# Transposed copies of the normalized rows: DMA transposes from the stored rows in place of TensorE turns

### What is the reference?

```python
# x: (16, 2048, 1024) float32; D = 1024, E = 8 experts, H = 512, K = 2
x = x + layernorm(attn_block(layernorm(x)))     # gated state mix, then a feed-forward of width 4096
xn = layernorm(x)
scores = sigmoid(xn @ gate_W) * route_scale      # the "logits"
topk_scores, topk_idx = top_k(scores, 2)
expert_out = ...                                 # gelu(xn @ W1[e]) @ W2[e], weighted, top 2 of 8
shared = gelu(xn @ Ws1 + bs1) @ Ws2 + bs2        # the shared expert, every token
x = x + layernorm(expert_out + shared)
```

### Which lines change?

`scr_xnT`, the turn on TensorE (`turn_xn`), the copies on ScalarE (`take_xn`) and the second store (`store_xnT`) are taken out. `xnT` is now filled by a transposing DMA from the rows in `scr_xn`, issued by SyncE behind weight chunk 15 of the next block, once the four row stores of the block have landed; the shared expert's `xs` and `xsL` buffers are filled by transposing DMAs from the same rows. Block 7's `xnT` load is issued after `load_xs(3)` and ahead of the last three weight pages, and `xsL[0]`, which ScalarE's queue loaded, moves to SyncE's queue.

```diff
--- before.py
+++ after.py
@@ -123,7 +123,6 @@
     scr_h2T = scratch("scr_h2T", [NB, P, DC, FT], BF16)
     scr_mix = scratch("scr_mix", [NSEQ, T, D], F32)
     scr_xn = [scratch(f"scr_xn{s}", [T, D], BF16) for s in range(NSEQ)]
-    scr_xnT = scratch("scr_xnT", [NB, P, DC, FT], BF16)
     scr_e = scratch("scr_e", [18, P, 4096], BF16)
     scr_y = [scratch(f"scr_y{s}", [TJ * P, D], F32) for s in range(NSEQ)]
 
@@ -335,7 +334,7 @@
         x1_ready = sem("x1_ready"); rx_ready = sem("rx_ready"); xn_ready = sem("xn_ready")
         x1_out = [sem(f"x1_out{i}") for i in range(TPF)]
         xnrow_out = [sem(f"xnrow_out{i}") for i in range(TPF)]
-        xnT_acc = sem("xnT_acc"); xnT_ready = sem("xnT_ready"); xnT_out = sem("xnT_out")
+        xnT_in = sem("xnT_in")
 
         logit_acc = sem("logit_acc"); lg_ready = sem("lg_ready"); score_ready = sem("score_ready")
         picks_ready = sem("picks_ready"); gf_ready = sem("gf_ready")
@@ -372,6 +371,9 @@
 
             for i in range(TPF):
                 w.wait_ge(xnrow_out[i], 16 * b)
+
+        def xn_rows(b):
+            return scr_xn[b // NF][(b % NF) * FT:(b % NF + 1) * FT, :]
 
         def sum_bufs(i):
 
@@ -444,12 +446,14 @@
                 sp.dma_start(out=page[i][:], in_=scr_e[i]).then_inc(w1_in if i < 8 else w2_in, 16)
 
             def load_xs(b, dst):
-                w.wait_ge(xnT_out, 16 * (b + 1))
-                sp.dma_start(out=dst, in_=scr_xnT[b]).then_inc(xs_in[b % 2], 16)
-
-            def store_xnT(b):
-                w.wait_ge(xnT_ready, DC * (b + 1))
-                sp.dma_start(out=scr_xnT[b], in_=xnT[:]).then_inc(xnT_out, 16)
+                xnrows_landed(w, b + 1)
+                sp.dma_start_transpose(out=dst, in_=xn_rows(b)).then_inc(xs_in[b % 2], 16)
+
+            def load_xnT(b):
+                xnrows_landed(w, b + 1)
+                if b:
+                    w.wait_ge(logit_acc, b)
+                sp.dma_start_transpose(out=xnT[:], in_=xn_rows(b)).then_inc(xnT_in, 16)
 
             for b in range(NB):
                 if b > 0:
@@ -457,8 +461,8 @@
                 for n in range(max(b * NCH, RING), (b + 1) * NCH):
                     r = n % NCH
                     load_chunk(n)
-                    if b > 0 and r == 18:
-                        store_xnT(b - 1)
+                    if b > 0 and r == 15:
+                        load_xnT(b - 1)
                     if b == NB - 2 and r % 6 == 0:
                         load_page(r // 6)
                     if b == NB - 1:
@@ -484,11 +488,10 @@
             x1_landed(w)
             w.wait_ge(xn_ready, NT)
             w.wait_ge(x1_ready, NT)
+            load_xnT(NB - 1)
             for i in range(13, 16):
                 load_page(i)
-            store_xnT(NB - 1)
             w.wait_ge(logit_acc, NB)
-            w.wait_ge(xnT_out, 16 * NB)
             sp.dma_start(out=Ws2V[:], in_=scr_e[17].rearrange("p (c n) -> p c n", c=4)).then_inc(ws2_in, 16)
 
 
@@ -496,6 +499,7 @@
                 w.wait_ge(y_copied, 2 * (n + 1))
                 sp.dma_start(out=scr_y[n // TJ][(n % TJ) * P:(n % TJ + 1) * P, :], in_=yev[n % 2][:]).then_inc(y_st[n % 2], 16)
             w.wait_ge(h_acc, NJ)
+            load_xs(4, xsL[0][:])
             load_xs(5, xsL[1][:])
             for b in (6, 7):
                 w.wait_ge(sh1_acc, 4 * (b - 1))
@@ -828,16 +832,10 @@
                         turn_x(F + 1)
 
 
-            def turn_xn(b):
-
-                w.wait_ge(xn_ready, TPF * (b + 1))
-                w.wait_ge(z_added, 8 * (b + 1))
-                for p in range(4):
-                    turn_rows(xnr, 4 + p, p).then_inc(xnT_acc, 1)
-
             def logits(b):
                 w.wait_ge(gateW_in, 16)
-                w.wait_ge(xnT_ready, DC * (b + 1))
+                w.wait_ge(xnT_in, 16 * (b + 1))
+                w.wait_ge(z_added, 8 * (b + 1))
                 for tt in range(TPF):
                     for kc in range(DC):
                         i = pe.matmul(bank(7)[:, tt * E:(tt + 1) * E], xnT[:, kc, tt * P:(tt + 1) * P],
@@ -885,8 +883,6 @@
                     if b == 0 and fc == 3:
                         w.wait_ge(mixed_ready, 2 * NT)
                         turn_h2(NB - 1, (4, 5, 6, 7))
-                    if b > 0 and fc == 22:
-                        turn_xn(b - 1)
                     if b > 0 and fc == 31:
                         logits(b - 1)
                 if b == 0:
@@ -1015,10 +1011,8 @@
                 free(v * 2)
                 free(v)
 
-            for b in range(NF - 1):
+            for b in range(NF):
                 shared_in(b, Ws1V, xs[b % 2])
-            turn_xn(NB - 1)
-            shared_in(NF - 1, Ws1V, xs[1])
             logits(NB - 1)
             turn_in(0)
             for n in range(NJ):
@@ -1178,7 +1172,6 @@
                     w.wait_ge(varx_ready, G + 1)
                     if b:
                         w.wait_ge(xnrow_out[tt], 16 * b)
-                        w.wait_ge(xnT_acc, 4 * b)
                     v.tensor_scalar(xnr[:, tt], zb[:, tt], mvx[:, tt, 0:1], rx[:, tt:tt + 1],
                                     ALU.subtract, ALU.mult).then_inc(xn_ready, 1)
 
@@ -1467,12 +1460,6 @@
                     normed2(F * TPF + tt)
 
 
-            def take_xn(b, c):
-                w.wait_ge(xnT_acc, 4 * b + c // 2 + 1)
-                if b:
-                    w.wait_ge(xnT_out, 16 * b)
-                s.copy(xnT[:, c], bankb(4 + c // 2, c % 2)).then_inc(xnT_ready, 1)
-
             def scores(q):
                 w.wait_ge(lg_ready, NF * (q + 1))
                 if q:
@@ -1489,17 +1476,12 @@
                     s.activation(slu[fc % 2][:], bank(2 * (fc % 2)), AF.Silu).then_inc(silu_ready, 1)
                     if b == 0 and fc == 3:
                         take_h2(NB - 1, (4, 5, 6, 7))
-                    if b and 22 <= fc < 30:
-                        take_xn(b - 1, fc - 22)
                 if b == NF:
                     scores(0)
 
 
             def take_shared(b):
                 for hc in range(4):
-                    if b == NF - 1:
-                        take_xn(NB - 1, 2 * hc)
-                        take_xn(NB - 1, 2 * hc + 1)
                     w.wait_ge(sh1_acc, 4 * b + hc + 1)
                     s.activation(hsT[b % NF][:, hc, :], bank(2 + hc % 2), AF.Gelu,
                                  bias=bs1c[:, hc:hc + 1]).then_inc(hs_ready, 1)
@@ -1552,8 +1534,6 @@
                     if i >= 1:
                         applied(i - 1)
             s.dma_start(out=Ws1L[:], in_=scr_e[16].rearrange("p (c n) -> p c n", c=DC)).then_inc(ws1_in, 16)
-            w.wait_ge(xnT_out, 16 * NB)
-            s.dma_start(out=xsL[0][:], in_=scr_xnT[NF]).then_inc(xs_in[0], 16)
             take_hidden(NJ - 1)
             take_y(NJ - 2)
             take_y(NJ - 1)
```

### Where does the old version spend its time?

How to read it: one execution, slowest core, us unless ns; L and a number is a source line. 1 busy time by engine, 2 the same in 40 slices (tenths; PEclk the granted TensorE clock), 3 DMA queues, 4 the chain that set the end, 5 groups by cost and what they waited for, 6 DMA issues and landing times.

```text
span 2695.8 us, 37277 instructions; the slowest of 8 cores (2683.8 to 2695.8 us)
## 1 busy us (share of the span) xinstructions
PE 2496.4 (93%) x12906; PEld 1168.3 (43%) x12906; DVE 1053.5 (39%) x1725; ACT 784.7 (29%) x1245; POOL 439.5 (16%) x724
## 2 busy tenths in 40 slices
PE   1999999999999999999999999999998999998652
PEld 0444444444444444444444444444444455444211
DVE  2766666776121513315133251431513321443333
ACT  1455555555310111201112011020111444443221
POOL 2011111000100100101001010010112122444244
PEclk9999999999999999999999999999999999999876
DMA  9478777621964597795988969875686556888766
GB/s 181 78 120 140 140 141 133 110 71 48 254 183 172 202 249 210 233 230 205 221 236 221 229 220 234 247 251 205 234 278 234 183 178 183 243 253 220 198 170 148
DMA packets 147906, 517.85 MB, mean 192 GB/s; under 512 B 15111, under 2 KB 62855, under 8 KB 116624
## 3 DMA queue, kind: packets, MB, share of 16 engines
q1 hardware_dynamic: 57456, 327.92, 36.9%
q0 software_dynamic: 89984, 185.46, 36.1%
q10 hardware_dynamic: 288, 2.10, 0.3%
HBM read 454.97 MB, written 160.43 MB: 228 GB/s over the span
## 4 chain that ended last, share of the span: by engine, by line
PE 82%; DMA 8%; DVE 3%; issue 3%; POOL 2%; ACT 1%; SPq 1%; DVEq 0%; POOLq 0%; ACTq 0%
PE pp L882 32%; PE pp L906 16%; PE pp L824 8%; PE pp L781 7%; PE pp L985 4%; PE pp L1009 4%; PE pp L791 3%; DMA y<-yb 1%; PE pp L718 1%; PE pp L930 1%; DMA xg<-scr_xn,TOK 1%; PE pp L967 1%; PE pp L958 1%; PE pp L799 1%; DMA h2Tin<-scr_h2T 1%
## 5 line engine op out<-in xcount | busy, mean ns | idle before, releaser
L882 PE MATMUL pp<-h2Tin,ring 128*128 128x512 bf16 x4096 | 888.3, 380 | 7.5 <-DMA ring<-scr_w 6.2
L882 PEld LDWEIGHTS pp<-h2Tin,ring 128*128 128x128 bf16 x4096 | 399.5, 98 | 491.3 <-issue 10.5
L1489 ACT ACTIVATE slu<-pp 128x512 f32<-128x512 f32 x256 | 152.8, 597 | 1035.6 <-PE pp L882 1035.6
L906 PE MATMUL pp<-ring,gT 128*128 128x512 bf16 x2048 | 443.4, 379 | 0.0
L1308 DVE TENSOR_TENSOR gT<-slu,pp 128x512 bf16<-128x512 f32 x256 | 176.0, 688 | 573.1 <-PE pp L882 559.1
L906 PEld LDWEIGHTS pp<-ring,gT 128*128 128x128 bf16 x2048 | 199.3, 98 | 240.3
L1320 DVE TENSOR_TENSOR zb<-zb,pp 128x512 f32<-128x512 f32 x64 | 44.0, 688 | 374.3 <-PE pp L906 374.3
L603 POOL TENSOR_SCALAR rz<-mvz 128x1 f32<-128x1 f32 x32 | 7.0, 219 | 913.5 <-DVE mvz L1162 913.5
L985 PE MATMUL pp<-page,xgT 128*128 x624 | 154.8, 393 | 0.0
L1009 PE MATMUL pp<-page,hgT 128*128 x624 | 147.7, 380 | 3.7 <-ACT yev L1520 3.7
L781 PE MATMUL pp<-hT,WdV 128*128 128x512 bf16 x512 | 121.8, 381 | 2.6 <-ACT hT L1397 2.6
(11 more groups left out here) (197 smaller groups left out, 2534.0 us busy)
## 6 DMA issues: line engine op xcount, KB each, us to landing
ring<-scr_w SPq DMA_DIRECT2D x192, 1024.0 KB, 8.0
scr_y<-yev SPq DMA_DIRECT2D x78, 512.0 KB, 4.3
xr<-x SPq DMA_DIRECT2D x32, 512.0 KB, 7.6
scr_mix<-xr SPq DMA_DIRECT2D x32, 512.0 KB, 3.3
zb<-scr_mix POOLq DMA_DIRECT2D x32, 512.0 KB, 9.7
xb<-x POOLq DMA_DIRECT2D x32, 512.0 KB, 7.7
scr_e<-W POOLq DMA_DIRECT2D x16, 1024.0 KB, 62.5
y<-zb POOLq DMA_DIRECT2D x32, 512.0 KB, 5.9
```

The source lines that it names most:

```text
L882: i = pe.matmul(bank(2 * (fc % 2) + kind), wv[:, kc, (fc % 4) * P:(fc % 4 + 1) * P], src[:, kc, :], start=(kc == 0), stop=(kc == DC - 1))
L906: i = pe.matmul(bank(4 + tt), gT[:, 8 * q + fc, tt * P:(tt + 1) * P], wv[:, fc, :], start=(q == 0 and fc == 0), stop=(q == 3 and fc == 7))
L1489: s.activation(slu[fc % 2][:], bank(2 * (fc % 2)), AF.Silu).then_inc(silu_ready, 1)
```

### How long did it take before?

| | before |
|---|---|
| measured time, median of 3 | 2735.47 us (2719.87 to 2736.8) |
| profiled execution, span of its slowest core | 2695.8 us |
| spans of the 8 cores | 2683.8 to 2695.8 us |
| PE busy (matmul) | 2496.4 us, 93% |
| VectorE / ScalarE / GpSimd busy | 39% / 29% / 16% |
| chain that ended last: PE / DMA | 82% / 8% |
| SyncE's and ScalarE's DMA queue (q1) | 327.92 MB, 36.9% of 16 engines' span |
| GpSimd's DMA queue (q0) | 185.46 MB, 36.1% |

### What was expected?

The prediction took TensorE as the limit in the feed-forward blocks. It summed 2735 - 20 (turns removed) + 10 (boundary to the experts) to about 2726 us, with a range of 2706 to 2810.

### What happened to the run time?

The kernel now needs 4.8% more time.

The change makes the kernel slower: 2875.49 us (median of six, 2862.72 to 2975.45) against 2733.89 us before, a ratio of 1.0483 with a 95% interval of 1.0428 to 1.0537. The forecast was 2726 us with a range up to 2810.

A forecast was written before the change was run, and what follows sets the result against it.

The forecast's parts named there:

- TensorE is the limit in the blocks, so what it doesn't do is gained, as long as the weight ring stays ahead: Feed-forward blocks: 107 gate/up matmuls run in 23.26 us without a gap, so TensorE work removed there is time gained.
- A turn costs TensorE 2.90 us, seven blocks give 20 us: Feed-forward blocks: one turn of 32 transposes holds TensorE for 2.90 us; removing it in seven blocks gains 20 us.
- A transposing load takes about 12 us, by plain loads of the same tile, so it fits into the 12 to 14 us of slack: Blocks, ahead of chunk 16: taken as 12 us, under about 12 to 14 us available; no stall or a small one.
- The strongest way to the other side: the load holds the queue for 25 us: TensorE stalls some 11 us in seven blocks, 35 us at the boundary: near 2825 us; slower by over 1%, chance 0.36.
- The boundary costs 10 us: Boundary to the experts: logits at 2100, not 2092.5; weight pages queue behind, shared-expert loads on TensorE's path; 10 us lost.
- Nothing at the tail: Tail: the first load starts at the same moment as before and the others have slack, so no cost.

### Why was the prediction wrong?

The main cause: a transposing DMA shares the 16 DMA engines packet by packet with GpSimd's casts of the expert weights, which the kernel issues at the same moment in blocks 1 to 5. Its 4,096 packets of 256 B pass one for one with the casts' 1,024 B packets (551 against 550 in one stretch of 10 us), and a cast packet takes 0.21 us of an engine where a transposing one without casts takes 0.024 us. So a load that is issued in 11.3 us without casts takes 41 to 46 us with them, and its last packet passes 47 to 60 us after the issue began. It also keeps SyncE's queue for 41 to 46 us, and so holds back the weight chunks. TensorE stands still for 19 to 32 us in each of those five blocks, 131 us in all. With 7.8 us of waiting for chunks right behind the stalls, some 2 us at the lower clock after each (an estimate) and some 12 us gained, that comes to about the 135.6 us by which core 0 is late before the boundary to the experts; its whole span is 132.4 us longer. With only the casts' place changed, so that they start when the load has landed, the kernel took 2705.34 us against 2703.26 us for the kernel before on the same chip. No run has a plain load in packets as small, so how much of this belongs to transposing and how much to the packet size alone stays open.

Two rows of the kernel before on which the points below rest: a turn in the middle of a block (core 0), and GpSimd's casts (number, size, median us to landing).

```profile
1288.07 1.95 PE L718 MATMUL pp<-eye_b,xnr 128*128 128x128 bf16 x32
...
scr_e<-W POOLq DMA_DIRECT2D x16, 1024.0 KB, 62.5
```

Point by point:

- *TensorE is the limit in the blocks, so what it doesn't do is gained, as long as the weight ring stays ahead.* Right where nothing stalls: a block takes 166.6 us instead of 168.35 us. In blocks 1 to 5 the condition failed, as the ring did not stay ahead.
- *A turn costs TensorE 2.90 us, seven blocks give 20 us.* The mechanism holds, the size was off. The 2.90 us was read at the boundary to the experts, where TensorE had just waited and its granted clock was 0.63; core 0's turn there took 3.31 us at a granted clock of 0.53. In the middle of a block, at clock 1.00, the same 32 transposes take 1.78 us (from 1288.07 to 1289.85 us on core 0). The gain is 1.8 us a block, some 12 us.
- *A transposing load takes about 12 us, by plain loads of the same tile, so it fits into the 12 to 14 us of slack.* This is the step that failed: beside casts it took 41 to 46 us to issue and 47 to 60 us to its last packet. A plain load of 1 MB, a weight chunk, is 128 packets of 8 KB; the transposing one is 4,096 of 256 B, and what it costs hung on who else was in the engines. The rows to ask were those of GpSimd's queue at that moment: cast loads of 62.5 us to landing in the page before. Twelve microseconds is near what the issue takes without casts (11.3 us in block 6, 20.3 us in block 7, beside more packets of GpSimd's row loads; 14.1 to 16.3 us in blocks 1 to 5 when the casts were held back). The slack was underrated: none of these loads, not even that of 20.3 us, made TensorE wait for `xnT`.
- *The strongest way to the other side: the load holds the queue for 25 us.* It named the mechanism (a held queue, the ring and the logits late), but with 25 us where 41 to 46 were measured, and in seven blocks where it was five; its 2825 us lay above the upper end of the range, 2810. With the logits made independent of the load, TensorE waited 140.6 us for weight chunks in place of 131.6 us for the load and 7.8 us for chunks, and the kernel still took 2857.38 us where the kernel before took 2703.26 us: the held queue alone is enough.
- *The boundary costs 10 us.* The size was near: 6.6 us on core 0 after the change, 9.8 us with the casts held back (107.4 us between the last two logits against 97.6 us in the kernel before with its casts moved alike). The way was partly another, so that the near hit is in part luck: the late last `xnT` load, with 7.5 us the largest term, made TensorE wait only 0.5 us (4.9 us of issue, the engines being quiet), while for a shared-expert load ahead of it, which the prediction named too, TensorE waited 16.9 us instead of 4.1.
- *Nothing at the tail.* Nearly so: TensorE waits 13.5 us for the first load there instead of 10.4 (16.1 instead of 10.8 with the casts held back).

So once the collision is out of the way, 10.7 us gained over six blocks meet 9.8 us lost at the boundary (core 0), and the change is worth nothing: 1.0011 (0.9994 to 1.0029). The kernel before with its casts in the same places took 2704.84 us, so the casts' place by itself is no part of this.

The Trainium skill, page "DMA: Bandwidth & Descriptors", section "Queues, rings and completion order", says that each DMA engine goes round the queues it has work for, a packet at a time. The trace agrees by its counts: beside the load's 4,096 packets all 3,072 cast packets of three casts passed, 3,965 to 4,004 with twice the casts, and the landing grew from 49.6 to 58.0 us in the median rather than doubling.

The page "Advanced Engine Details and Errata" of the Trainium skill, section "X-Bar Transpose (TRN2)", says that "TRN2 transpose DMAs are as fast as regular DMAs". The trace comes near that for a load in quiet engines (7.0 us to landing, where plain chunks of the same size took 4.7 us at the least and 8.0 us in the median before the change), and differs beside casts (60.7 us at the most), where the measurement decides.

### What carries over to other kernels?

Price a DMA by its packets and by who is in the engines at that moment, not by the bytes: here a transfer of many small packets got one turn per packet of the other queue, and each of those took 0.21 us of an engine. When work moves from a compute engine to a queue that feeds a ring, look at what the queue's next transfers are needed for, and at the bulk transfers of other queues that start at the same time; those without a deadline can be made to wait for the small-packet one, which here cost nothing (2705.34 us against 2703.26). And read the price of an instruction at the clock at which the change will save it.

### What did the runs show of the hardware that was not expected?

- SyncE's issue of a transposing DMA lasts most of its transfer: 4.9 of 7.0 us to landing in quiet engines, 41 to 46 us beside casts with the last packet at 47 to 60 us, against 0.32 us for issuing a plain load of the same size. Nothing behind it was issued meanwhile.
- Two queues that alternated small packets filled the engines without moving much: DMA share 1.17 at 94 GB/s during a stall, against 1.01 at 392 GB/s in the 7 us after it.
- Doubling the competing casts left the issue time as it was (median 41.6 us, then 40.3) and moved the landing alone, by 8.4 us in the median.
